# Contraction of pair products with the products standing and the pair weights moving, on one core

### What is the reference?

```python
e = jnp.stack([tbl_f[ids[:, f]] for f in range(39)], axis=1)      # (512, 39, 16)
# _cin(inputs=e, weights=[W0, W1])
for W in weights:                     # W0 (39*39, 128), W1 (39*128, 128)
    z = jnp.einsum('bmd,bnd->bdmn', X0, Xi)
    z = z.reshape(z.shape[0], z.shape[1], M0 * mi)
    Xi = jnp.einsum('bdp,po->bod', z, W)          # x1 is the first of these
    res.append(Xi)
z = jnp.sum(jnp.concatenate(res, axis=1), axis=-1)   # (512, 256)
h = jnp.concatenate([z, dense_ctx], axis=1)
h = jnp.maximum(h @ W_top1 + b_top1, 0.0)
h = jnp.maximum(h @ W_top2 + b_top2, 0.0)
y = h @ W_top3
```

### Which lines change?

The two operands of the contraction swap roles. Before, the pair weights (117 rows by 128 maps) were the stationary operand and 512 columns of products moved. After, 128 columns of products (a chunk of 8 samples by 16 dims) are the stationary operand and the 128 columns of the pair weights move, so that one matmul becomes four, each into 128 columns of the same bank. x1 arrives with samples and dims on the partitions, which is the form that the gram matmuls read. The four transposes of each block of 512 columns, their PSUM fill and one of the two ScalarE copies go. The copy that is left writes `turned` and waits for the gram matmuls of two blocks before. In the last tile VectorE makes the very last copy, and the `late_hidden` matmuls are interleaved with the last two gram blocks.

```diff
 def chunk_items(t, q):
-    return [(0.5, 1, [("fields", t, q, 0)]), (0.5, 1, [("turn", t, q, 0)]), (1.2, 0, [("gram", t, q, 0)])]
+    return [(0.5, 2, [("fields", t, q, 0)]), (1.2, 0, [("gram", t, q, 0)])]
...
     t, q = TILES - 1, QUADS - 1
-    steps = [("turn", t, q - 1, 0), ("last_turn", t, q, 0), ("gram", t, q - 1, 0)]
-    steps += [("late_hidden", t - 1, i, 0) for i in range(H2)] + [("gram", t, q, 0)]
+    steps = []
+    for i in range(H2):
+        steps += [("late_hidden", t - 1, i, 0), ("gram", t, q - 1 + i, 0)]
...
-        x1 = sb("x1", [MAPS, HALVES * WIDE])
+        pairs_sb = sb("pairs_sb", [ROWS, 2, PASSES, MAPS])
...
             def keep_x1(s):
                 _, t, h, i, part = s
                 q = HALVES * h + part
                 act.wait_ge(contracted, 2 * number(t, h, i) + (2 if whole(t) else part + 1))
-                if t == 0 and q == HALVES:
-                    act.wait_ge(pair_lo_ready, 1)
-                if t >= 1:
-                    act.wait_ge(turn_full, turn_fill["turn", t - 1, q, 0] + 1)
-                copy(x1[:, quad_columns(q)], sums[:, part * BANK:(part + 1) * BANK]).then_inc(x1_out, 1)
-
-            def keep_turned(s):
-                n = quad_number(*s[1:3])
-                act.wait_ge(turn_full, turn_fill[s] + 1)
+                n = quad_number(t, q)
                 if n >= 2:
                     for g in range(2):
                         act.wait_ge(wide_full[g], wide_fill[g]["gram", *divmod(n - 2, QUADS), 0] + 1)
-                copy(turned[n % 2][:, :, :].rearrange("p c n -> p (c n)"), turn_bank[:, :]).then_inc(turn_out, 1)
...
+                copy(turned[n % 2][:, :, :].rearrange("p c n -> p (c n)"), sums[:, part * BANK:(part + 1) * BANK]).then_inc(x1_out, 1)
...
                 if i == 0 and n > 0:
                     pe.wait_ge(x1_out, 2 * (HALVES * t + h - 1) + part + 1)
-                cols, k = quad_columns(part), ORDER[i]
-                hi, lo = prod_hi[n % HIS][rows, cols], prod_lo[n % LOS][rows, cols]
-                terms = [(pair_w, prod[n % PRODS][rows, cols])] if whole(t) else [(pair_hi, hi), (pair_lo, hi), (pair_hi, lo)]
-                for at, (weights, moving) in enumerate(terms):
-                    last = mm(sums[:, cols], weights[rows, k, :], moving, start=(i == 0 and at == 0),
-                              stop=(i == PASSES - 1 and at == len(terms) - 1))
+
+                k = ORDER[i]
+                for c in range(QUAD):
+                    cols, to = chunk_columns(part * QUAD + c), sums[:, part * BANK + c * MAPS:part * BANK + (c + 1) * MAPS]
+                    hi, lo = prod_hi[n % HIS][rows, cols], prod_lo[n % LOS][rows, cols]
+                    terms = [(prod[n % PRODS][rows, cols], pair_w)] if whole(t) else [(hi, pair_hi), (hi, pair_lo), (lo, pair_hi)]
+                    for at, (products, weights) in enumerate(terms):
+                        last = mm(to, products, weights[rows, k, :], start=(i == 0 and c == 0 and at == 0),
+                                  stop=(i == PASSES - 1 and at == len(terms) - 1), skip_group_check=True)
                 last.then_inc(contracted, 1)
-
-            def turn_x1(s):
-                _, t, q, _ = s
-                pe.wait_ge(x1_out, QUADS * t + q + 1)
-                pe.wait_ge(one_hot_ready, lanes_first[s])
-                wait_bank(turn_out, turn_fill[s])
-                for c in range(QUAD):
-                    last = transpose(turn_bank[:, c * MAPS:(c + 1) * MAPS], x1[:, chunk_columns(q * QUAD + c)], eye_sb[:, :])
-                last.then_inc(turn_full, 1)
```

More of the change, by code:

```diff
@@ L270, in build @@
         y_sb = sb("y_sb", [1, BATCH])
-        mirror_w = x1[0:ROWS, 0:PASSES * MAPS].rearrange("p (k o) -> p k o", o=MAPS)
-        pair_w = x1[0:ROWS, WIDE:WIDE + PASSES * MAPS].rearrange("p (k o) -> p k o", o=MAPS)
+        pair_w, mirror_w = pairs_sb[:, 0, :, :], pairs_sb[:, 1, :, :]
         lane_block_sb = sb("lane_block_sb", [128, 1 + SMALL_BLOCKS])
@@ L332, in build @@
                 lane_fill[s[1]] = len(turn_fill)
-            if s[0] in ("turn", "fields"):
+            if s[0] == "fields":
                 lanes_first[s] = PICK_GROUPS + len(lane_fill)
-            if s[0] in ("turn", "fields"):
                 turn_fill[s] = len(turn_fill)
@@ L370, in build @@
         tops_full, tops_out = sem("tops_full"), sem("tops_out")
-        last_turn_full, last_turn_out = sem("last_turn_full"), sem("last_turn_out")
+        last_x1_out = sem("last_x1_out")
         last_full, last_out = [sem(f"last_full{i}") for i in range(2)], [[sem(f"last_out{i}_{e}") for e in range(2)] for i in range(2)]
@@ L667, in spread_fields, with keep_last_x1 @@
                                         ALU.mult).then_inc(turn_out, 1)
-            def keep_turned(s):
-                n = quad_number(*s[1:3])
-                dve.wait_ge(turn_full, turn_fill[s] + 1)
+            def keep_last_x1():
+                n = TILES * QUADS - 1
+                dve.wait_ge(contracted, 2 * number(TILES - 1, HALVES - 1, PASSES - 1) + PARTS)
                 for g in range(2):
                     dve.wait_ge(wide_full[g], wide_fill[g]["gram", *divmod(n - 2, QUADS), 0] + 1)
-                nc.vector.tensor_copy(turned[n % 2][:, :, :].rearrange("p c n -> p (c n)"), turn_bank[:, :]).then_inc(turn_out, 1)
+                nc.vector.tensor_copy(turned[n % 2][:, :, :].rearrange("p c n -> p (c n)"), sums[:, BANK:]).then_inc(last_x1_out, 1)
             def keep_gram(s):
@@ L689, in _ @@
             for s in STEPS:
-                if s[0] == "turn" and s[1] == TILES - 1 and s[2] == QUADS - 2:
-                    keep_turned(s)
+                if s[0] == "late_hidden" and s[2] == 0:
+                    keep_last_x1()
                 if s[0] == "gram" and s[1] == TILES - 1 and s[2] >= QUADS - 2:
@@ L853, in _ @@
                     round_product(s)
-                if s[0] == "contract" and s[3] == PASSES - 1:
+                if s[0] == "contract" and s[3] == PASSES - 1 and s[1:] != (TILES - 1, HALVES - 1, PASSES - 1, PARTS - 1):
                     keep_x1(s)
[L856 to L859, removed]
                 if s[0] == "last_z2" and s[2] % 2 == 0:
@@ L945, in contract @@
                     pe.wait_ge(x1_out, 2 * (HALVES * t + h - 1) + part + 1)
-                cols, k = quad_columns(part), ORDER[i]
-                hi, lo = prod_hi[n % HIS][rows, cols], prod_lo[n % LOS][rows, cols]
-                terms = [(pair_w, prod[n % PRODS][rows, cols])] if whole(t) else [(pair_hi, hi), (pair_lo, hi), (pair_hi, lo)]
-                for at, (weights, moving) in enumerate(terms):
-                    last = mm(sums[:, cols], weights[rows, k, :], moving, start=(i == 0 and at == 0),
-                              stop=(i == PASSES - 1 and at == len(terms) - 1))
-                last.then_inc(contracted, 1)
-            def turn_x1(s):
-                _, t, q, _ = s
-                pe.wait_ge(x1_out, QUADS * t + q + 1)
-                pe.wait_ge(one_hot_ready, lanes_first[s])
-                wait_bank(turn_out, turn_fill[s])
-                for c in range(QUAD):
-                    last = transpose(turn_bank[:, c * MAPS:(c + 1) * MAPS], x1[:, chunk_columns(q * QUAD + c)], eye_sb[:, :])
-                last.then_inc(turn_full, 1)
[L963 to L970, removed]
+                k = ORDER[i]
[6 more added lines that the diff above has]
+                                  stop=(i == PASSES - 1 and at == len(terms) - 1), skip_group_check=True)
+                last.then_inc(contracted, 1)
             def part_cols(i):
@@ L992, in last_dense @@
                 pe.wait_ge(top_in, TOP_IN)
-                pe.wait_ge(x1_out, TILES * QUADS)
+                pe.wait_ge(x1_out, TILES * QUADS - 1)
+                pe.wait_ge(last_x1_out, 1)
                 pe.wait_ge(turn_out, len(turn_fill))
@@ L1037, in gram_block @@
                 if s == LAST_QUAD:
-                    pe.wait_ge(last_turn_out, 1)
+                    pe.wait_ge(last_x1_out, 1)
                 else:
-                    pe.wait_ge(turn_out, turn_fill["turn", t, q, 0] + 1)
+                    pe.wait_ge(x1_out, n + 1)
                 pe.wait_ge(turn_out, turn_fill["fields", t, q, 0] + 1)
@@ L1059, in layer2 @@
                     wait_bank(tops_out, top_fill(t, 0))
-                    if t == TILES - 1:
-                        pe.wait_ge(last_turn_out, 1)
                     if t == 0:
@@ L1138, in _ @@
                     pick_blocks(i - 1)
-            do = {"left": fill_left, "idle": turn_idly, "twist": twist_fields, "contract": contract, "turn": turn_x1, "fields": turn_fields,
-                  "gram": gram_block, "last_turn": turn_last, "last_dense": last_dense,
+            do = {"left": fill_left, "idle": turn_idly, "twist": twist_fields, "contract": contract, "fields": turn_fields,
+                  "gram": gram_block, "last_dense": last_dense,
```

### What did one profiled run look like?

One profiled execution on the slowest core, in us unless ns is written; L12 is line 12 of the kernel. 1 busy time (PEld: TensorE's weight loads), 2 busy tenths in 40 slices (PEclk: granted clock), 3 DMA queues, 4 the chain that ended last, 5 costly groups with the idle time before them and its releaser, 6 DMA issues.

```text
span 240.1 us, 4753 instructions
## 1 busy us (share of the span) xinstructions
PE 223.0 (93%) x1764; PEld 175.5 (73%) x1764; DVE 164.3 (68%) x203; ACT 119.0 (50%) x213; POOL 122.4 (51%) x103
## 2 busy tenths in 40 slices
PE   2979999997989899999999999579989999999996
PEld 1867984444644688988877798478857898877995
DVE  2399665787986999796869947097869958623101
ACT  1878031236124888644675835065777543564202
POOL 4777777777778878888888887600000000000000
PEclk9999999999799999999999999959999999999999
DMA  5999516666756667567765630104667562000000
GB/s 136 283 273 306 132 25 184 185 180 182 183 141 186 176 185 200 162 189 187 174 183 178 188 96 6 10 0 124 182 169 184 155 185 74 0 3 1 3 0 0
DMA packets 16295, 32.49 MB, mean 135 GB/s; under 512 B 5067, under 2 KB 7849, under 8 KB 16273
## 3 DMA queue, kind: packets, MB, share of 16 engines
q1 hardware_dynamic: 13104, 31.38, 45.3%
q0 software_dynamic: 3168, 0.82, 3.8%
HBM read 7.42 MB, written 0.00 MB: 31 GB/s over the span
## 4 chain that ended last, share of the span: by engine, by line
POOL 49%; PE 31%; issue 14%; POOLq 2%; DMA 2%; DVE 1%; ACT 1%; DVEq 0%; ACTq 0%
POOL emb L530 49%; PE sums L950 9%; PE top_bank L1068 8%; PE wides L1051 4%; POOLq L228 2%; PE wides L919 2%; PE turn_bank L960 1%; PE top_bank L1078 1%; DMA emb<-tbl,ids_sb 1%; PE turn_bank L1030 1%; DMA ids_sb<-ids 1%; PE top_bank L1088 1%; PE top_bank L1079 1%; PE turn_bank L980 1%; PE top_bank L1080 1%
## 5 line engine op out<-in xcount | busy, mean ns | idle before, releaser
L530 POOL DMA_INDIRECT emb<-tbl,ids_sb x99 | 122.2, 1234 | 32.6 <-issue 29.9
L642 DVE TENSOR_TENSOR prod_lo<-prod,prod_hi 117x1024 fp32r<-117x1024 f32 (+1 forms) x42 | 51.3, 1222 | 20.2 <-ACT prod_hi L752 20.1
L628 DVE TENSOR_TENSOR prod<-left,right 117x1024 f32<-117x1024 f32 (+1 forms) x42 | 51.2, 1218 | 3.9 <-PE sums L950 1.9
L752 ACT CAST prod_hi<-prod 117x1024 fp32r<-117x1024 f32 (+1 forms) x42 | 44.4, 1057 | 7.9 <-DVE prod L628 6.5
L1068 PE MATMUL top_bank<-gram,w_sb 128*128 128x128 f32 x312 | 38.0, 278 | 0.0
L1068 PEld LDWEIGHTS top_bank<-gram,w_sb 128*128 128x128 f32 x312 | 36.1, 192 | 1.8 <-issue 1.4
L950 PE MATMUL sums<-prod_hi,pair_hi 117*128 117x512 f32 (+1 forms) x84 | 37.2, 443 | 0.1
L950 PE MATMUL sums<-prod_hi,pair_lo 117*128 117x512 f32 (+1 forms) x84 | 33.2, 395 | 0.0
L950 PE MATMUL sums<-prod_lo,pair_hi 117*128 117x512 f32 (+1 forms) x84 | 33.2, 395 | 0.0
L789 ACT COPY gram<-wides 128x320 f32<-128x320 f32 x60 | 21.3, 440 | 16.8 <-PE wides L1051 16.8
L950 PE MATMUL sums<-prod,x 117*128 117x512 f32 (+1 forms) x56 | 28.6, 639 | 0.0
(11 more groups left out here) (114 smaller groups left out, 247.1 us busy)
## 6 DMA issues: line engine op xcount, KB each, us to landing
right<-left SPq DMA_DIRECT2D x155, 156.0 KB
emb<-tbl,ids_sb POOLq DMA_INDIRECT x99
gram<-small SPq DMA_DIRECT2D x3, 256.0 KB, 4.4
wt<-W_top SPq DMA_DIRECT2D x1, 768.0 KB
wt<-W_top SPq DMA_DIRECT2D x1, 512.0 KB
gram<-small SPq DMA_DIRECT2D x2, 240.0 KB, 3.1
x<-W_pairs SPq DMA_DIRECT2D x1, 409.5 KB
x<-W_mirror SPq DMA_DIRECT2D x1, 409.5 KB
```

Source lines behind the costliest of these rows:

```text
L530: nc.gpsimd.indirect_dma_start(emb[t % 2][:, f, :], None, tables[f], bass.IndirectOffsetOnAxis(ap=ids_sb[:, t, f:f + 1], axis=0)).then_inc ...
L628: nc.vector.tensor_tensor(to[rows, :], left[t % 2][rows, half(h)], factor[rows, :], ALU.mult).then_inc(products_ready, 1)
L642: nc.vector.tensor_tensor(prod_lo[n % LOS][rows, :], prod[n % PRODS][rows, :], prod_hi[n % HIS][rows, :].bitcast(F32), ALU.subtract).then_ ...
L752: copy(prod_hi[n % HIS][rows, :], prod[n % PRODS][rows, :]).then_inc(hi_ready, 1)
```

### How fast was the old version?

| | before |
|---|---|
| median of 3 runs | 241.03 us |
| profiled execution, its own time | 241.97 us |
| its span in the profile | 240.1 us |
| mean granted TensorE clock | 0.979 |
| PE busy | 223.0 us (93%), 1,764 matmuls |
| PEld busy (weight loads) | 175.5 us (73%) |
| DVE / ACT / POOL busy | 164.3 / 119.0 / 122.4 us |
| fp32r contraction matmuls, 512 columns | 3 x 84 instructions, mean 443, 395 and 395 ns |
| fp32 contraction matmuls (tile 0), 512 columns | 56 instructions, mean 639 ns |
| transposes of x1 | 64 instructions |

### What happened to the run time?

Slower: a run takes 36.5% more time than it did.

The changed kernel takes 328.56 us (median of 4 runs, 325.95 to 329.69) against 241.19 us before: slower by a ratio of 1.365 (95% interval 1.357 to 1.373), above the top of the forecast range. A ratio compares only the fast executions of two kernels, those within 1.5% of the quickest one, and so differs a little from the quotient of the medians.

What follows compares the result with a forecast made beforehand. The prediction took TensorE to bound the kernel where the change acts. It summed 241 + 57 (short matmuls) - 7 (transposes) - 4 (idle time) - 1 (end) = 286 us and predicted 284 us, range 236 to 304 us.

Steps and rivals of the forecast that it cites:

- What bounds the kernel: Where the change acts: TensorE bounds the kernel, busy 23.00 of 23 us at full clock from 195 to 218 us.
- The pace of a short matmul: Contraction of tiles 1 to 3: 1,008 matmuls of 128 columns at 0.115 us, 116 us, 57 us more than before.
- What goes: Savings set against the slower contraction: 7 us of transposes, about 4 us of idle time, about 1 us at the end.
- The transposes of x1: 64 transposes at 0.110 us each go, saving 7 us.
- the idle time ahead of tile 3: From 130 to 157 us TensorE has 3.6 us to spare while tile 3 waits for gathers; absorbs about 4 us.
- the end: The end of the kernel loses a transpose and a copy in series, saving about 1 us.
- The sum: Whole kernel: 241 + 57 - 7 - 4 - 1 = 286 us, with 284 us predicted.
- Overlapping loads at 0.058 us a matmul: Contraction: fp32r loads overlap each other and the matmuls, kernel 234 us; no own chance, 0.18 for faster by over 2%.
- a pace of two fp32 instructions: Contraction: a short fp32r matmul takes two instructions of 0.119 us, kernel over 400 us; one chance in eight.

### Why the prediction failed: the loads were priced, the clock was not

**What bounds the kernel: right.** TensorE was said to bound the kernel. After the change it is 97% busy, and ScalarE waits 41 us for the contraction to free its buffers.

**The pace of a short matmul: right.** From two rows of weight loads (190 ns for 128 columns, 82 ns for one) the forecast took a load to need about 108 ns that 512 moving columns hide and 128 do not, and estimated 0.115 us a matmul. It is 0.110 us at full clock: 24 matmuls of a pass in 2.63 us, where 6 long ones took 1.39 us. This is half of the loss: +52 us, where 57 were forecast. That the load is the cause is shown: with the operands in their old roles and 128 columns moved the kernel took 338.47 us; with 256 moved, 242.16 us; and with 128 moved but only 64 loaded, 24 matmuls took 1.44 us for 2.63, and the kernel 253.41 us. The Trainium skill, "TensorE: Matmul & The Clock Gate", section "LDWEIGHTS (loading the stationary operand)", says that a load takes its columns divided by 1.2 in nanoseconds, whatever the rows. By that, 128 columns are 107 ns, an estimate from the page. The trace agrees at full clock, with 110 ns a matmul; at half clock a matmul takes 217 to 221. The same page of the Trainium skill, section "Back-to-back issue gap", puts 128-column matmuls at about 81 ns each; these fp32r ones with 128 loaded columns take 110, and the measurement decides.

**What goes: right in kind.** The transposes of x1 were put at 7 us, the idle time ahead of tile 3 at 4 and the end at 1. The kernel with short matmuls and the transposes kept is 10 us slower than the changed one, where 7 to 8 were forecast for transposes and end; some of its transposes run at half clock, so this is no measure of their price at full clock. The idle time ahead of tile 3 is gone: TensorE is busy without a pause from 80 to 280 us.

**The sum: wrong, a term was missing.** The step that failed is "Sum: 241 + 57 - 7 - 4 - 1 = 286 us", from which 284 us were forecast. It priced all work at full clock and put a change of the clock at nothing, without a reason; it had read the full clock only in a busy stretch of the kernel before. The measured 328.56 us have two causes of equal size: the exposed loads, +52 us, and the granted clock, which falls to half for 31 to 34 us in the first half of each of tiles 1 to 3 although PE is busy without a pause. The mean clock went from 0.979 to 0.828, which by an estimate (span times the missing share of the clock) is 51 us of the 87 us of added span. In these stretches TensorE does little but short fp32r matmuls: from 83.76 to 114.37 us they take 26.15 of 30.6 us. Four fp32 matmul instructions added behind each bank there, 18 us of work, keep the clock and make the kernel faster, 302.17 us (295.46 in the execution that kept the highest mean clock, 0.994); nearly as much work added as short fp32r matmuls (16 us at full clock) leaves the valleys and gives 360.0 us. Where fewer loads were exposed, no such valley came either: the mean clock was 0.986 with 256 columns moved, 0.980 with 64 columns loaded in five of seven passes, and 0.993 (246.02 us, one execution) with the high and low weights moved side by side as 256 columns, two loads for three. With the measured pace and the clock's term the same sum is 241 + 52 - 7 - 4 - 1 + 51 = 332 us.

**The rivals that were named.** Overlapping loads at 0.058 us a matmul (234 us) and a pace of two fp32 instructions (over 400 us) did not come about. A pace near the first, 0.060 us, is seen only when the load is halved; about 0.22 us, near the second, does appear, but as the same work at half clock.

What stays open: which property of the short fp32r stretch lowers the clock. The two runs with added work differ in the kind of matmul and in its data as well, since the added fp32 matmuls had the identity as both operands; whether the kind alone decides is not shown. Short falls of 3 to 7 us also come in kernels without the exposed loads (two in the profile before), and no run explains them.

### What carries over to other kernels?

Before splitting a matmul or swapping its operands, count loads as well as moved columns: with 128 columns loaded in fp32r, 256 moving columns cover a load and 128 do not, so two terms that share a standing operand are better moved side by side where PSUM has room. (The run that did it, 246.02 us, let the low term fall into a neighbour's columns; a form that keeps the two apart and adds them was not timed.) Then ask what the clock will do in the new stretch: a busy PE is no promise of a full clock, and a stretch that becomes load-bound may be charged twice. Read the granted clock in windows before explaining a slow engine by its work.

### What did the runs show of the hardware?

- The granted clock fell from 1.00 to 0.50 while PE was busy 3.00 of 3.00 us, in the changed kernel near 83.8, 162 and 237 us, and came back each time during the 32 fp32 matmuls of the second layer. The Trainium skill, "TensorE: Matmul & The Clock Gate", section "Part 1: The HAM clock gate (the "warmup" mystery)", says that the clock gate follows how busy the PE has recently been; the PE row of this profile was full at each fall, so that row alone does not foretell the clock.
- Adding work bought time: with 18 us of fp32 matmuls added, the clock loss went from 56.3 to 10.2 us and the kernel from 328.56 to 302.17 us. With 16 us (at full clock) of short fp32r matmuls in the same places it took 360.0 us.
- A short fp32r matmul takes 0.110 us at full and 0.217 us at half clock; with 64 loaded columns it takes 0.060 us. A 256-column one takes 0.118 us with the same load as the 128-column one.
